# Sums of the softmax inside the attention: all eight blocks of keys summed by ScalarE's accumulator output instead of five

## The chip, the cores and the metric

One core of a Trainium2 chip runs the whole program. The metric is the device time of one execution in microseconds (us). The kernel before takes 2490.59 us, the median of three executions (2490.19 to 2495.9).

## What is computed

The program is one attention layer with its MLP and one two-way Mamba layer behind it, on x of shape (2, 64, 64, 256). The change lies in the attention, where every (b, i, l) with eight heads h of 32 numbers attends over l:

```python
scores = jnp.einsum('bilhd,bljhd->biljh', q, k) / np.sqrt(d_k)
att = jax.nn.softmax(scores, axis=2)
out = jnp.einsum('biljh,bilhd,bljhd->bijhd', att, v1, v2)
```

The softmax runs over l, 64 entries, for each (b, i, j, h). A score is exponentiated after the row's extreme is taken off, the 64 exponentials are summed, and each is multiplied by the inverse of the sum.

## The kernel before

Three stages follow each other: the attention (`block_attention`, to about 1134 us of the span), the MLP, and the Mamba layer (from about 1500 us). The change touches the attention alone.

**Pairs and stretches.** The eight heads are worked in four pairs. Softmax of pair 0 is done beside the projections, ahead of 260 us. From there on the program runs 256 steps, 64 for each pair; a stretch is the 64 steps that form the products of one pair, and m is the number of a step in its stretch (0 to 63). While stretch n (1 to 4) forms the products of pair n - 1, the softmax of pair n is worked between the products; the fourth stretch has products alone. The stretches begin at 260.5, 487.6, 712.8 and 937.7 us of the span.

**A step.** VectorE (DVE) multiplies attention weights with 22 of the 32 numbers of v2, which lie in PSUM (`product`, L330, `av<-att,v2ps`), and GpSimd (POOL) does the other ten, which lie in SBUF (L330, `av<-att,v2sb`). There are two buffers of products (`av[t % 2]`), so a product of step t waits on the semaphore `i_done` until TensorE (PE) has worked step t - 2. TensorE takes the products of a step as two rows (`row`, L509), each in four strips: the first two strips need DVE's product, the third and fourth also POOL's (L505 to L508). There are three banks for the rows; ScalarE (ACT) copies each row out (`evict`, L650), and row r waits until row r - 3 has been copied out (L503).

**The softmax beside it.** The scores of a pair lie in `raw` as 64 columns j, two heads each, of 64 numbers l. They are worked in eight blocks of eight columns (`JK = 8`, `NK = 8`). For block k: DVE finds the least (`least_of`, L380), ACT exponentiates 16 rows of 64 numbers in place (`exps`), DVE has the sums and inverts them (`invert`, L389), POOL multiplies the block by the inverses (`norm`, L351), TensorE turns it in two parts (`turn`, L495) and ACT copies the parts into `att` (`copy_att`, L615).

**Who forms the sums.** `SUMS_BY_ACT = 5` decides it for the pairs 1 to 3. In blocks below it the exponential also gives its sum (L605); from block 5 on ACT only exponentiates (L603) and DVE sums the block (L387), with a semaphore between the sum and the inverse, as it does for all eight blocks of pair 0:

```python
if n == 0 or k >= SUMS_BY_ACT:
    dve.tensor_reduce(rsum[:, js, :], raw[:, js, :, :], AX_X, ALU.add).then_inc(summed, 1)
```

**The order.** Every engine's order is fixed by tables over m. `PER_STEP` gives the columns that ACT exponentiates in a step (2, 1, 2, 1 in steps 13 to 26, then 2, 2, 1 from step 34 to 63), behind that step's two copies, its weights (`build`, L641) and its `copy_att`. From it follow the steps in which DVE works behind its product: the least of blocks 6 and 7 in steps 45 and 50, the inverses of blocks 4 to 7 in steps 43, 48, 53 and 57. POOL's `norm` of a block follows its product one step later (44, 49, 54, 58), and the two turns in the two steps after that. The sums of blocks 5 to 7 stand right ahead of the inverses in steps 48, 53 and 57.

**The rest of a stretch.** In its first steps TensorE forms the scores of the next pair, whose keys SyncE's queue (SP) loads (L242), in one queue with the stores of the results (L260, eight for every two steps) and the loads of v1 and v2 (L251, L247).

Of the kernel before, what the change touches and what calls it, by code (L numbers as in the profile page):

```python
# [112 lines left out]
def block_attention(nc, x, W, qk_dram, v_dram, out_dram):  # L113
# [16 lines left out]
    NK = N // JK  # L130
    STEPS = N
    XN = TOK // CHUNK
    SUMS_BY_ACT = 5
    NX = 4
    TERMS = [(k, xn, wn) for k in range(KT) for xn, wn in SPLIT]
    with ExitStack() as ctx:
# [239 lines left out]
        def _(dve):  # L376
# [6 lines left out]
            def invert(n, k):  # L383
                js = slice(k * JK, (k + 1) * JK)
                dve.wait_ge(exped, n * NK + k + 1)
                if n == 0 or k >= SUMS_BY_ACT:
                    dve.tensor_reduce(rsum[:, js, :], raw[:, js, :, :], AX_X, ALU.add).then_inc(summed, 1)  # L387
                    dve.wait_ge(summed, k + 1 if n == 0 else NK + (n - 1) * (NK - SUMS_BY_ACT) + k - SUMS_BY_ACT + 1)
                dve.reciprocal(rinv[:, js, :], rsum[:, js, :]).then_inc(inverted, 1)  # L389
# [194 lines left out]
        def _(act):  # L584
# [10 lines left out]
            def exps(n, j0, j1):  # L595

                for j in range(j0, j1):
                    if j % JK == 0:
                        act.wait_ge(least_found, n * NK + j // JK + 1)
                    for h in range(2):  # L600
                        a = raw[:, j, h, :]
                        if n == 0 or j >= SUMS_BY_ACT * JK:
                            ins = act.activation(a, a, ACT.Exp, scale=-1.0, bias=least[:, j, h:h + 1])  # L603
# [1212 lines left out]
def build(nc, T, out):  # L1816

    def scratch(name, shape):
        return nc.dram_tensor(name, shape, F32, kind="Internal").ap()

    qk = scratch("qk_t", (2 * E, TOK))
    v = scratch("v", (TOK, 2 * E))
    mixed = scratch("mixed_t", (E, TOK))
    x1 = scratch("x1", (TOK, E))
    by_rows = scratch("by_rows", (TOK, E))
    with nc.cleanup_on_exit():
        block_attention(nc, T["x"], T, qk, v, mixed)
    W = {d: {n[3:]: a for n, a in T.items() if n.startswith(d + "_")} for d in ("mh", "mv")}
    W["mh"]["fc_b"] = T["fc_b"]
    W2 = (W["mh"], W["mv"])  # L1830
    dt_dram = [scratch(n, shape) for n, shape in (("dA_rows", (TOK * NH,)), ("dA_cols", (TOK * NH,)),
                                                  ("dt_raw", (TOK, NH)))]
    with ExitStack() as ctx:
        carried = Carried(nc, ctx)
        with nc.cleanup_on_exit():
            block_mlp(nc, T["x"], mixed, T, x1, W2, carried)
        block_mamba(nc, W2, x1, out, by_rows, carried, dt_dram)
# [39 lines left out]
```

## Time and profile before

| | |
|---|---|
| three executions | 2495.9, 2490.59, 2490.19 us |
| the profiled execution, its own time | 2494.16 us |
| its span, first to last instruction | 2492.3 us |
| mean granted TensorE clock | 0.970 of full |
| busy: TensorE / DVE / ACT / POOL | 2126.9 / 2015.0 / 1287.2 / 1014.1 us |
| sums by DVE (L387) | 17, 1.21 us each |
| exponentials with a sum by ACT (L605) | 240 |
| exponentials without (L603) | 272 |

The profiled execution has 1.9 us around its span. It is 3.6 us above the median of the three. Of the 17 sums by DVE eight belong to pair 0 and nine to pairs 1 to 3. Idle time in the rows is that of the engine just ahead of the instruction, with the engine that ended it.

### The profile page before, as it was taken

To read this page: it belongs to the slowest core of one execution; us is meant where nothing else is said; L and a number is where in the kernel's file an instruction comes from. 1 tells how busy PE (TensorE), PEld (TensorE's weight loads), DVE (VectorE), ACT (ScalarE), POOL (GpSimd) and SP (SyncE) were. 2 spreads that over 40 slices of the span, in tenths; PEclk is the share of its full clock that TensorE was granted. 3 is DMA by queue.
4 is the path that set the end of the run, shared out by engine and by line. 5 is a ranking of instruction groups with operands and counts; after the bars stand their busy time and mean duration, and the time that the engine had idled before them with its cause. 6 is when DMAs were issued, how large, how long until landed. Compare 5 with 4: busy or idle time off the path is not lost. (4 is left out here: it accounts for less than half of the span.)

```text
span 2492.3 us, 42420 instructions
## 1 busy us (share of the span) xinstructions
PE 2126.9 (85%) x16632; PEld 1389.7 (56%) x16632; DVE 2015.0 (81%) x2393; ACT 1287.2 (52%) x2690; POOL 1014.1 (41%) x513
## 2 busy tenths in 40 slices
PE   8999866776677766665999978999999999999998
PEld 7877411231132211113777756777777777777776
DVE  4426699979988999994777767888888888888886
ACT  3337567657756764541232334555555555555553
POOL 1103699979988999991110001111112111111111
PEclk9999999989999999998999998999999999999999
DMA  7668322124121212103332215232222323333332
GB/s 236 232 211 249 90 61 36 28 52 85 20 51 28 36 19 40 25 12 86 95 96 78 87 39 111 69 73 71 69 75 72 80 77 89 93 94 92 85 77 60
DMA packets 302502, 204.43 MB, mean 82 GB/s; under 512 B 202720, under 2 KB 280032, under 8 KB 297696
## 3 DMA queue, kind: packets, MB, share of 16 engines
q1 hardware_dynamic: 293600, 168.17, 27.8%
q0 software_dynamic: 8704, 33.56, 3.7%
q8 instruction: 132, 2.16, 0.4%
q14 instruction: 66, 0.54, 0.1%
HBM read 133.76 MB, written 67.90 MB: 81 GB/s over the span
## 5 line engine op out<-in xcount | busy, mean ns | idle before, releaser
L330 DVE TENSOR_TENSOR att_av<-att_att,att_v2ps 128x2816 f32<-128x2816 f32 (+2 forms) x288 | 775.4, 2751 | 53.6 <-PE att_bank L509 52.5
L330 POOL TENSOR_TENSOR att_av<-att_att,att_v2sb 128x1280 f32<-128x1280 f32 x256 | 745.2, 2931 | 79.7 <-PE att_bank L509 75.1
L509 PE MATMUL att_bank<-att_av,att_w 128*32 128x512 f32 x4096 | 532.9, 624 | 252.0 <-DVE att_av L330 219.6
L509 PEld LDWEIGHTS att_bank<-att_av,att_w 128*32 128x32 f32 x4096 | 131.2, 111 | 592.7 <-issue 333.3
L650 ACT ACTIVATE att_ev<-att_bank 128x512 f32<-128x512 f32 x512 | 299.0, 596 | 300.1 <-PE att_bank L509 229.9
L1693 DVE SCALAR_TENSOR_TENSOR mb_cv<-mb_bank,mb_cw,mb_cv 128x504 f32<-128x504 f32 (+2 forms) x480 | 343.1, 730 | 126.4 <-ACT mb_cv L1516 121.3
L1336 POOL TENSOR_TENSOR mb_rstd<-mb_ms,mb_neghalf 128x4 f32<-128x4 f32 x32 | 32.3, 1009 | 793.6 <-DVE mb_ms L1737 793.6
L1397 PE MATMUL mb_bank<-mb_xT_hi,dt_win_hi 128*128 128x512 f32 x576 | 241.7, 420 | 36.8 <-DVE mb_cv L1693 35.4
L1455 PE MATMUL mb_bank<-mb_wf,mb_y 128*128 128x256 f32 x1024 | 245.1, 387 | 0.6 <-DVE mb_y L1733 0.6
L1397 PE MATMUL mb_bank<-mb_xT_lo,dt_win_hi 128*128 128x512 f32 x576 | 229.0, 398 | 0.0
L1397 PE MATMUL mb_bank<-mb_xT_hi,dt_win_lo 128*128 128x512 f32 x576 | 228.7, 397 | 0.0
L1455 PEld LDWEIGHTS mb_bank<-mb_wf,mb_y 128*128 128x128 f32 x1024 | 187.8, 191 | 50.4 <-issue 26.8
L1516 ACT ACTIVATE mb_cv<-mb_bank,mb_cw 128x512 f32<-128x512 f32 x160 | 110.5, 690 | 202.4 <-PE mb_bank L1397 198.2
L1397 PEld LDWEIGHTS mb_bank<-mb_xT_hi,dt_win_hi 128*128 128x128 f32 x576 | 108.9, 189 | 88.7 <-DVE mb_cv L1693 61.9
L1702 DVE TENSOR_TENSOR_SCAN mb_S<-mb_dAb,mb_inj 128x512 f32<-128x512 f32 x128 | 152.5, 1212 | 0.0
L1329 POOL TENSOR_TENSOR mb_inj<-mb_diag,dt_dt 128x512 f32<-128x512 f32 x128 | 130.0, 1047 | 33.8 <-DVE mb_S L1702 33.7
L1397 PEld LDWEIGHTS mb_bank<-mb_xT_hi,dt_win_lo 128*128 128x128 f32 x576 | 109.1, 189 | 26.5
L1536 ACT ACTIVATE mb_xc<-mb_cv,mb_cb 128x512 f32<-128x512 f32 x128 | 92.0, 718 | 57.8 <-DVE mb_cv L1693 57.8
L1397 PEld LDWEIGHTS mb_bank<-mb_xT_lo,dt_win_hi 128*128 128x128 f32 x576 | 109.3, 190 | 21.3
L919 PE MATMUL mlp_bank<-mlp_hT,mlp_w 128*128 128x512 f32 x256 | 117.8, 598 | 0.0
L931 PE MATMUL mlp_bank<-mlp_w,mlp_hid 128*128 128x256 f32 x512 | 116.0, 379 | 0.2 <-ACT mlp_hid L993 0.2
L1444 PEld LDWEIGHTS mb_bank<-mb_S,mb_xtok 64*64 64x64 f32 x4096 | 106.7, 136 | 14.2 <-issue 11.3
(182 smaller groups left out, 3326.1 us busy)
## 6 DMA issues: line engine op xcount, KB each, us to landing
att_xin<-in_x SPq DMA_DIRECT2D x32, 512.0 KB, 4.4
qk_t<-att_qk POOLq DMA_DIRECT2D x16, 1024.0 KB, 5.1
v<-att_vs POOLq DMA_DIRECT2D x16, 1024.0 KB, 5.2
mixed_t<-att_ev SPq DMA_DIRECT2D x1024, 8.0 KB
mb_dAb<-dA_rows SPq DMA_DIRECT2D x32, 512.0 KB, 5.7
mb_dAb<-dA_cols SPq DMA_DIRECT2D x32, 512.0 KB, 6.1
att_q<-qk_t SPq DMA_DIRECT2D x8, 1024.0 KB, 9.8
att_kb<-qk_t SPq DMA_DIRECT2D x128, 64.0 KB, 2.1
```

What stands on the lines that cost most here:

```text
L330: return eng.tensor_tensor(av[t % 2][:, :, d0:d1, :], a.unsqueeze(2).broadcast_to((P, 2, d1 - d0, N)), v2.unsqueeze(1).broadcast_to((P, 2, ...
L509: mm = pe.matmul(bank[r % NB][s * M:(s + 1) * M, :], w[i // WB % 2][:, i % WB, s, :], av[r // 2 % 2][:, i % 2, s * STRIP_D:(s + 1) * STRIP ...
L650: act.activation(ev[e % 2][:, i % EB, :], bank[(c * N + i) % NB][:, :], ACT.Copy).then_inc(o_copied, 1)
L919: mm = pe.matmul(HID_[m][:, :], w1[:, k, m * P:(m + 1) * P], hT[u][:, k, :], start=(k == 0), stop=(k == KT - 1))
L931: mm = pe.matmul(OUT_[t // 2][:, (t % 2) * E:(t % 2 + 1) * E], hid[:, k, t * P:(t + 1) * P], w2[:, k, :], start=(i == 0), stop=(i == FT - 1))
L1329: pool.tensor_tensor(inj[:, p], diag[:, :].unsqueeze(1).broadcast_to((P, NH, L)), dtt[way(c)][:, c % NCHUNK * PAIR + p, :].unsqueeze(2).br ...
L1397: mm = pe.matmul(PR_[b][:, :], win_[w][:, k, col:col + P], xT_[x][:, k, :], start=(n == 0), stop=(n == 3 * KT - 1))
L1444: mm = pe.matmul((YA_, YB_)[half][q][h2 * HD:(h2 + 1) * HD, col:col + L], xtok[r, p, h * HD:(h + 1) * HD], S[r, p, h * L:(h + 1) * L], sta ...
L1455: mm = pe.matmul(YA_[t // 2][:, (t % 2) * E:(t % 2 + 1) * E], y[:, m, t * P:(t + 1) * P], wf[way(c)][:, m, :], start=(m == 0), stop=(m == ...
L1516: act.activation(cv[:, m, :], PR_[j % 2][:, :], ACT.Copy, scale=cw[way(c)][:, m, TAPS - 1:TAPS])\
L1693: dve.scalar_tensor_tensor(out=dst, in0=src, scalar=cw[way(c)][:, m, TAPS - 1 - back:TAPS - back], in1=dst, op0=ALU.mult, op1=ALU.add)\
L1702: dve.tensor_tensor_scan(S[:, p, :], dAb[:, p, :], inj[:, p].rearrange("p h t -> p (h t)"), 0.0, ALU.mult, ALU.add).then_inc(scanned, 1)
```

## The change

The constant goes from 5 to 8. For pairs 1 to 3 the condition on `k` is then never met, so DVE sums no block of theirs; `exps` takes its other branch for every column. Pair 0 is as before.

```diff
-    SUMS_BY_ACT = 5
+    SUMS_BY_ACT = 8
```

The instructions of DVE in the later half of a stretch (a least is L380, a product L330, a sum L387, an inverse L389), as the difference of the two kernels; the same stands in each of the first three stretches:

```order
 L380 TENSOR_REDUCE att_least<-att_raw 128x16
 L330 TENSOR_TENSOR att_av<-att_att,att_v2ps 128x2x1408 x3
-L387 TENSOR_REDUCE att_rsum<-att_raw 128x16
 L389 RECIPROCAL att_rinv<-att_rsum 128x16
 L330 TENSOR_TENSOR att_av<-att_att,att_v2ps 128x2x1408 x2
 L380 TENSOR_REDUCE att_least<-att_raw 128x16
 L330 TENSOR_TENSOR att_av<-att_att,att_v2ps 128x2x1408 x3
-L387 TENSOR_REDUCE att_rsum<-att_raw 128x16
 L389 RECIPROCAL att_rinv<-att_rsum 128x16
 L330 TENSOR_TENSOR att_av<-att_att,att_v2ps 128x2x1408 x4
-L387 TENSOR_REDUCE att_rsum<-att_raw 128x16
 L389 RECIPROCAL att_rinv<-att_rsum 128x16
```

Three sums leave each stretch, nine in all, with their semaphores; nothing else of DVE moves, and the inverse is now the instruction that waits for ACT's exponentials.

The instructions of ACT around the first column of block 5, in steps 41 and 42 of the first stretch, before:

```order
L615 ACTIVATE att_att<-att_x 128x128x4
L605 ACTIVATE att_raw,att_rsum<-att_raw,att_least 128x64 x2
L650 ACTIVATE att_ev<-att_bank 128x512 x2
L603 ACTIVATE att_raw<-att_raw,att_least 128x64 x4
L650 ACTIVATE att_ev<-att_bank 128x512 x2
```

and in the changed kernel:

```order
L615 ACTIVATE att_att<-att_x 128x128x4
L605 ACTIVATE att_raw,att_rsum<-att_raw,att_least 128x64 x2
L650 ACTIVATE att_ev<-att_bank 128x512 x2
L605 ACTIVATE att_raw,att_rsum<-att_raw,att_least 128x64 x4
L650 ACTIVATE att_ev<-att_bank 128x512 x2
```

Each of the 48 exponentials of blocks 5 to 7 in a stretch takes the other form in its old place, 144 in all. The orders of TensorE, POOL and SP are the same in both kernels.

## Rows read from the trace of the kernel before

**Rows 1.** Busy time of each engine by windows: stretch 3 (columns named first):
```profile
core 0: us, PE busy (x) PEld busy (x) DVE busy (x) ACT busy (x) POOL busy (x), PEclk, DMA share, GB/s
712.80:937.70 224.90, 165.15 (x1344) 58.67 (x1344) 206.97 (x92) 150.16 (x409) 200.49 (x73) 0.95 0.20 36
```
**Rows 2.** The same view: steps 45 to 58 of stretch 3; a half-clock window:
```profile
874.20:922.50 48.30, 31.23 (x248) 9.60 (x248) 48.20 (x24) 33.35 (x85) 47.44 (x19) 1.00 0.12 21
471.50:475.00 3.50, 3.15 (x16) 0.86 (x20) 3.20 (x2) 0.60 (x1) 2.91 (x2) 0.51 0.06 13
```
**Rows 3.** DVE in order of time, stretch 3: an inverse alone, one with sum:
```profile
871.06 0.24 DVE L389 RECIPROCAL att_rinv<-att_rsum 128x16 f32<-128x16 f32 x1
871.22 6.02 DVE L330 TENSOR_TENSOR att_av<-att_att,att_v2ps 128x2816 f32<-128x2816 f32 x2
...
887.28 1.21 DVE L387 TENSOR_REDUCE att_rsum<-att_raw 128x16 f32<-128x1024 f32 x1
...
888.69 6.02 DVE L330 TENSOR_TENSOR att_av<-att_att,att_v2ps 128x2816 f32<-128x2816 f32 x2
```
**Rows 4.** POOL in order of time, stretch 3, from step 53:
```profile
901.01 5.93 POOL L330 TENSOR_TENSOR att_av<-att_att,att_v2sb 128x1280 f32<-128x1280 f32 x2 [0.81 <-PE att_bank L509]
...
920.29 1.90 POOL L351 TENSOR_TENSOR att_raw<-att_raw,att_rinv 128x1024 f32<-128x1024 f32 x1
922.16 20.59 POOL L330 TENSOR_TENSOR att_av<-att_att,att_v2sb 128x1280 f32<-128x1280 f32 x7
```
**Rows 5.** Stretch 3: POOL's step 27 behind a norm, DVE's step 29:
```profile
815.60 2.91 POOL L330 TENSOR_TENSOR att_av<-att_att,att_v2sb 128x1280 f32<-128x1280 f32 x1
...
820.52 9.21 DVE L330 TENSOR_TENSOR att_av<-att_att,att_v2ps 128x2816 f32<-128x2816 f32 x5 [0.60 <-PE att_bank L509]
```
**Rows 6.** Stretches 1 to 3: POOL's waits, POOL's step 59, DVE's 61:
```profile
444.63 11.61 POOL L330 TENSOR_TENSOR att_av<-att_att,att_v2sb 128x1280 f32<-128x1280 f32 x4 [0.99 <-PE att_bank L509]
471.50 2.91 POOL L330 TENSOR_TENSOR att_av<-att_att,att_v2sb 128x1280 f32<-128x1280 f32 x1
478.36 3.08 DVE L330 TENSOR_TENSOR att_av<-att_att,att_v2ps 128x2816 f32<-128x2816 f32 x1
676.09 5.92 POOL L330 TENSOR_TENSOR att_av<-att_att,att_v2sb 128x1280 f32<-128x1280 f32 x2 [0.86 <-PE att_bank L509]
697.26 2.93 POOL L330 TENSOR_TENSOR att_av<-att_att,att_v2sb 128x1280 f32<-128x1280 f32 x1
703.52 3.08 DVE L330 TENSOR_TENSOR att_av<-att_att,att_v2ps 128x2816 f32<-128x2816 f32 x1
928.44 3.08 DVE L330 TENSOR_TENSOR att_av<-att_att,att_v2ps 128x2816 f32<-128x2816 f32 x1
```
**Rows 7.** Stretch 1: DVE from step 60, behind the half clock:
```profile
475.36 13.45 DVE L330 TENSOR_TENSOR att_av<-att_att,att_v2ps 128x2816 f32<-128x2816 f32 x7 [0.66 <-PE att_bank L509]
```
**Rows 8.** ACT, stretch 3: exponentials with a sum, and four without:
```profile
860.65 0.34 ACT L605 ACTIVATE att_raw<-att_raw,att_least 128x64 f32<-128x64 f32 x1
860.89 0.19 ACT L605 ACTIVATION_READ_ACCUMULATOR att_raw<-att_raw,att_least 128x1 f32 x1
...
861.65 0.33 ACT L605 ACTIVATE att_raw<-att_raw,att_least 128x64 f32<-128x64 f32 x1
...
884.55 1.05 ACT L603 ACTIVATE att_raw<-att_raw,att_least 128x64 f32<-128x64 f32 x4
```
**Rows 9.** The start of stretch 3: SP's queue, and DVE's step 6:
```profile
716.35 6.23 SPq L260 DMA_DIRECT2D mixed_t<-att_ev  x8
722.69 3.16 SPq L247 DMA_DIRECT2D att_v2in<-v  x2
725.89 6.14 SPq L242 DMA_DIRECT2D att_kb<-qk_t  x8
...
738.55 3.09 DVE L330 TENSOR_TENSOR att_av<-att_att,att_v2ps 128x2816 f32<-128x2816 f32 x1 [7.24 <-PE att_bank L509]
```
**Rows 10.** DVE, stretch 3: the inverse of block 3 and its wait:
```profile
854.83 0.25 DVE L389 RECIPROCAL att_rinv<-att_rsum 128x16 f32<-128x16 f32 x1 [1.64 <-ACT att_raw L605]
```

## The prediction
> **What bounds the kernel now.** The chain of waits comes first: it ends in the Mamba stage and says nothing of the attention, where the change lies, so the attention is read by itself, from windows of each engine's busy time and from the instructions in order of time.
>
> In the windows the reader is to see which engine has no air. Over the whole of stretch 3 DVE is busy 206.97 of 224.90 us and POOL 200.49; ACT has 150.16 [rows 1]. Most of what DVE lacks lies in the first steps. In steps 45 to 58, which hold the three sums, DVE is busy 48.20 of 48.30 us: it is the bound there, and each microsecond taken from it would be a microsecond of the stretch if nothing else stood close. But POOL is busy 47.44 of the same 48.30 [rows 2]. It has the same 14 products, and three norms. So the question is not what a sum costs, but how soon POOL takes DVE's place.
>
> In the order of time the reader is to see that DVE follows itself without a gap, and POOL too, but for one wait of 0.81 us in step 53 [rows 4]. In the first and second stretch it is also one wait, 0.99 and 0.86 [rows 6]. These are the only slack that POOL has between the inverse of block 5 and step 59.
>
> **The change, part by part.**
>
> *Nine sums leave DVE.* From the start of a sum to the product behind its inverse it is 887.28 to 888.69, 1.41 us; where ACT forms the sum, the inverse and its way to the product take 871.06 to 871.22, 0.16 [rows 3]. A sum with its semaphore therefore costs 1.25 us, and nine of them 11.25; three in each stretch are 3.75. That is the upper end of what the removal can give, and only where DVE is what ends last. The eight sums of pair 0 stay.
>
> *POOL then ends last.* POOL's last norm (block 7) comes behind its product 58 and takes 1.90 us; product 59 begins at 922.16 in stretch 3 [rows 4]. DVE's product 61 goes into the buffer of product 59, so it waits until TensorE has worked step 59, and that needs POOL's product 59. What this way takes is seen at step 27, which also follows a norm: POOL ends at 815.60 + 2.91 = 818.51, and DVE's step 29 starts at 820.52 behind a wait of 0.60 for TensorE: 2.01 us [rows 5]. There the sums are already ACT's, so these rows show on a small scale what I expect behind block 7.
>
> Without sums DVE could begin product 61 of stretch 3 at 928.44 - 3.75 = 924.69 [rows 6]. POOL can come forward by its 0.81 at most, since all else in its row is work: product 59 then begins at 921.35, ends 2.92 later (the mean of the two in rows 6) at 924.27, and step 61 begins at 926.28. That is 2.16 us earlier than now, not 3.75. In stretch 2 it is 697.26 - 0.86 + 2.93 + 2.01 = 701.34 against 703.52, 2.18 earlier. In stretch 1 it is 471.50 - 0.99 + 2.91 + 2.01 = 475.42 against 478.36, 2.94 earlier [rows 6]. The larger number of stretch 1 has a cause: behind its third sum TensorE's granted clock is 0.51 from 471.5 to 475.0, its level of 1.2 GHz [rows 2], and DVE's step 60 waits 0.66 us for TensorE [rows 7]. TensorE had stood still while DVE summed. I take it that this stretch of half clock does not come back, since the stand becomes shorter; if it does, stretch 1 gives about 2.2.
>
> Behind step 61 the gain holds. POOL's seven products from 59 on take 20.59 us, 2.94 each, against 3.01 of DVE's (6.02 for two), and POOL's row has no further norm until step 20 of the next stretch; DVE is the bound again [rows 3, 4].
>
> *144 exponentials give their sums.* Four without a sum take 1.05 us, so with 0.34 for one they follow each other by 0.24. With a sum they begin at 860.65 and, three later, at 861.65: 0.33 [rows 8]. So one costs 0.10 more as a lower bound, 14 us over all and 4.7 in a stretch; the upper bound counts the whole read of the accumulator, 0.19, which is 27 and 9.1. I take the lower, because it is measured from start to start with the reads between. In steps 45 to 58 ACT is free for 48.30 - 33.35 = 14.95 us [rows 2]. The change takes away 4.7 of that by work and up to 3.75 by a shorter stretch; 6.5 are left, and about 2 at the upper bound. On the path I count zero. If this cover were gone, ACT's copies of the rows would come late. A row waits for the copy of the third row before it, so a copy may be late by about a step before TensorE stands.
>
> *The inverse now waits for ACT.* The sum waited on the same exponentials before, and its 1.21 us and semaphore came between. The last exponentials of blocks 5, 6 and 7 are in steps 46, 51 and 55, the inverses in 48, 53 and 57: two products, some 6 us, lie between. I count zero; the other end is in the rivals.
>
> *Other engines.* TensorE, POOL and SP issue the same instructions in the same order. POOL's norm waits for an inverse that is earlier than before. No DMA is added. What is late next is POOL, as above.
>
> *The sum.* 2.94 + 2.18 + 2.16 = 7.3 us. The profiled execution took 2494.16 us and would take 2486.9. It stands 3.6 above the median of the three shown; on the median of 2490.59 the same 7.3 give **2483.3 us**.
>
> *A rule against the row.* POOL at 47.44 of 48.30 is what cuts 11.25 down to 7.3 [rows 2]. The Trainium skill (Perfetto Trace Analysis, Identifying the Most-Contended Engine) advises to find the engine with the highest occupancy and to optimize that one first. By that reading DVE, at 48.20, is the one to relieve and the whole 11.25 would come off; the rows say that the second engine is 0.8 us behind the first, and I go by them.
>
> **The rivals.**
>
> *POOL does not bind.* If POOL's products or norms ran ahead in some way that the rows do not show, for instance quicker without a sum of DVE beside them, all 11.25 and the 0.7 of the half clock would come: 2490.6 - 12.0 = 2478.6. For it: DVE is the busiest. Against it: steps 27 to 29, where DVE waits for exactly this with no sum beside [rows 5]. The rule of the Trainium skill named above (Perfetto Trace Analysis) points this way. Chance 0.10.
>
> *The next stretch takes the gain back.* In the first steps of stretch 3 SP's queue has eight stores, then the load of v2, then the keys, and DVE's step 6 waits 7.24 us until TensorE has the scores behind it [rows 9]. If these loads landed at a time of their own, what stretches 1 and 2 gain would be waited away, and only stretch 3, which has products alone behind it, would keep its 2.2: 2488.4. For it: the wait is far larger than the gain, and half-clock windows may fall otherwise there. Against it: the loads stand behind the last stores of the stretch, which wait for the last rows, so they should move forward with them. Chance 0.18.
>
> *Slower: the inverse stands for ACT.* In stretch 3 the inverse of block 3, which ACT sums, stands 1.64 us until the exponentials are done [rows 10]. If ACT, with 0.10 more for each exponential, fell behind so that all nine inverses stood so long, DVE would lose 14.8 us against 11.25 gained; POOL's slack would be of no use, since it too waits for the inverses, and the kernel would take 2490.6 + 3.5 = 2494.1. It decides when ACT is over two steps late at the end of a block; from a loss of 1.25 for each block on the change is no gain. For it: the wait of 1.64 is there today, with ACT's sums. Against it: 14.95 us of idle in the same steps [rows 2]. Chance 0.06.
>
> **How the numbers follow.** The forecast (7.3 us, with half-clock windows that come or go at the edges, which move it by 2 either way) has 0.66, the rivals 0.10, 0.18 and 0.06. The range reaches from the first rival, 2478.5, to somewhat above the second, 2489.0; it leaves out about 0.15. About 0.3%, 7.5 us, is what a measurement of this kernel can tell from no change. The forecast lies 0.2 us inside it, so its 0.66 are split nearly evenly, a little more to no change: 0.31 faster, 0.35 same. With the first rival faster has 0.41, and with the second rival same has 0.53; I move 0.03 from same to faster, for half-clock windows that may go in the other stretches too: 0.44 and 0.50. Slower is the third rival, 0.06.
>
> **What would show it.** Right: 8 sums by DVE instead of 17; in steps 49 to 58 DVE without sums; POOL without its waits in steps 51 to 53; a wait of DVE for TensorE of about 1.5 us in step 61 of each stretch; stretch 3 about 2.2 us shorter; exponentials of blocks 5 to 7 spaced 0.33. Wrong: no wait in step 61 (the first rival), a longer wait in steps 5 to 9 of stretches 2 and 3 (the second), inverses that wait for ACT (the third).

## The result, and the profile after

The changed kernel takes 2487.07 us, the median of 12 executions (2485.33 to 2491.61); beside it the kernel before took 2495.39 (2490.19 to 2497.6). The ratio is 0.9969, with a 95% interval of 0.9961 to 0.9978: by it 7.7 us less, between 5.5 and 9.7 (the two medians differ by 8.3). The forecast was 7.3 less. On two further occasions the same kernel gave a ratio of 0.9968 and 0.9963.

The profiled execution took 2488.98 us, 5.2 less than the one of before; its span is 2487.2. The page after, engines' busy time and the group of ACT's exponentials with a sum:

```profile
PE 2141.8 (86%) x16632; PEld 1396.7 (56%) x16632; DVE 2003.4 (81%) x2384; ACT 1298.0 (52%) x2834; POOL 1012.7 (41%) x513
...
L605 ACT ACTIVATE att_raw<-att_raw,att_least 128x64 f32<-128x64 f32 x384 | 128.5, 338 | 0.8
```

All 384 exponentials of pairs 1 to 3 give their sums now, 240 before; DVE has nine instructions less and 11.6 us less of work, ACT 10.8 us more.

DVE in order of time, stretch 3, answers to [rows 3, 6]:

```profile
882.81 0.24 DVE L389 RECIPROCAL att_rinv<-att_rsum 128x16 f32<-128x16 f32 x1
882.97 6.02 DVE L330 TENSOR_TENSOR att_av<-att_att,att_v2ps 128x2816 f32<-128x2816 f32 x2
...
911.13 0.25 DVE L389 RECIPROCAL att_rinv<-att_rsum 128x16 f32<-128x16 f32 x1
911.30 9.02 DVE L330 TENSOR_TENSOR att_av<-att_att,att_v2ps 128x2816 f32<-128x2816 f32 x3
921.52 9.21 DVE L330 TENSOR_TENSOR att_av<-att_att,att_v2ps 128x2816 f32<-128x2816 f32 x5 [1.21 <-PE att_bank L509]
931.20 1.22 DVE L330 TENSOR_TENSOR att_av<-att_att,att_v2ps 128x1024 f32<-128x1024 f32 x1 [0.46 <-ACT att_v2ps L632]
932.63 14.07 DVE L330 TENSOR_TENSOR att_av<-att_att,att_v2ps 128x1024 f32<-128x1024 f32 x6 [0.22 <-ACT att_v2ps L632]
```

The reader is to see three things. The inverse of block 5 goes by in 0.16 us (882.81 to 882.97), where it was 1.41 with the sum. Product 61, at 921.52, has a wait of 1.21 us for TensorE that was not there. And the first two pieces of the next stretch wait 0.46 + 0.22 us for ACT's copy of v2.

POOL over the same time, answers to [rows 4]:

```profile
901.27 1.96 POOL L351 TENSOR_TENSOR att_raw<-att_raw,att_rinv 128x1024 f32<-128x1024 f32 x1
903.14 11.65 POOL L330 TENSOR_TENSOR att_av<-att_att,att_v2sb 128x1280 f32<-128x1280 f32 x4
914.68 1.97 POOL L351 TENSOR_TENSOR att_raw<-att_raw,att_rinv 128x1024 f32<-128x1024 f32 x1
916.54 29.27 POOL L330 TENSOR_TENSOR att_av<-att_att,att_v2sb 128x1280 f32<-128x1280 f32 x10
```

The wait of 0.81 is gone and nothing else has taken its place: POOL works from one row into the next. Product 59 ends near 919.5, and DVE's product 61 starts 2.0 us later, the way that [rows 5] showed.

Between the two stands TensorE's step 59:

```profile
917.46 1.05 PE L509 MATMUL att_bank<-att_av,att_w 128*32 128x512 f32 x4 [0.71 <-ACT att_ev L650]
919.57 1.91 PE L509 MATMUL att_bank<-att_av,att_w 128*32 128x512 f32 x12 [1.05 <-POOL att_av L330]
```

TensorE works the first four matmuls of the step, which need DVE's product alone, then stands 1.05 us until POOL's product 59 is there, and is done at 921.48; DVE's product 61 starts at 921.52.

The windows of busy time, first steps 45 to 58 of stretch 3, answers to [rows 2]; then 405 to 521 us, which holds the place of the half clock of before:

```profile
869.70:914.24 44.54, 33.39 (x248) 10.05 (x248) 44.54 (x20) 36.44 (x129) 44.54 (x17) 1.00 0.13 23
...
405.00:521.00 116.00, 90.78 (x740) 33.14 (x732) 106.76 (x45) 78.68 (x233) 107.71 (x39) 1.00 0.20 37
```

The 14 steps take 44.54 us instead of 48.30, which is the three sums less; in them DVE and POOL are both busy all of the time, and ACT still has 8.1 us free. The granted clock stays at its full level, 2.4 GHz, through the end of stretch 1.

### The profile page after: what moved, and what is told of

Its sections match the earlier page's. It is cut to its first block and busy times, and to the rows that moved or that the text cites. A ratio compares the mean times of both kernels' runs of the same rounds, so it can differ in the third digit from the quotient of the medians.

```text
span 2487.2 us, 42555 instructions
## 1 busy us (share of the span) xinstructions
PE 2141.8 (86%) x16632; PEld 1396.7 (56%) x16632; DVE 2003.4 (81%) x2384; ACT 1298.0 (52%) x2834; POOL 1012.7 (41%) x513
## 3 DMA queue, kind: packets, MB, share of 16 engines
q8 instruction: 132, 2.16, 0.4%
## 5 line engine op out<-in xcount | busy, mean ns | idle before, releaser
L330 DVE TENSOR_TENSOR att_av<-att_att,att_v2ps 128x2816 f32<-128x2816 f32 (+2 forms) x288 | 775.5, 2749 | 59.5 <-PE att_bank L509 56.9
L330 POOL TENSOR_TENSOR att_av<-att_att,att_v2sb 128x1280 f32<-128x1280 f32 x256 | 744.6, 2936 | 73.7 <-PE att_bank L509 69.6
L509 PE MATMUL att_bank<-att_av,att_w 128*32 128x512 f32 x4096 | 546.9, 618 | 233.4 <-DVE att_av L330 190.2
L509 PEld LDWEIGHTS att_bank<-att_av,att_w 128*32 128x32 f32 x4096 | 136.7, 111 | 581.0 <-issue 283.4
L605 ACT ACTIVATE att_raw<-att_raw,att_least 128x64 f32<-128x64 f32 x384 | 128.5, 338 | 0.8
```

The costliest lines, as they stand in the source:

```text
L330: return eng.tensor_tensor(av[t % 2][:, :, d0:d1, :], a.unsqueeze(2).broadcast_to((P, 2, d1 - d0, N)), v2.unsqueeze(1).broadcast_to((P, 2, ...
L509: mm = pe.matmul(bank[r % NB][s * M:(s + 1) * M, :], w[i // WB % 2][:, i % WB, s, :], av[r // 2 % 2][:, i % 2, s * STRIP_D:(s + 1) * STRIP ...
```

## Experiments

Theory A is the prediction's: behind the sums DVE meets POOL's last norms. Theory B lets each sum count by itself, theory C lets ACT's sums take back a part, theory D puts DVE's wait on TensorE or ACT themselves. The whole time has a spread of some 2 us in its ratio, so each kernel is also read by what its steps 46 to 65 take: from the start of DVE's product 46 to that of product 1 of the next stretch, worked out from the starts in each trace (before, stretch 3: 878.29 to 941.08). Ratios are against the kernel before on the same chip.

| kernel | ratio (95% interval) | steps 46 to 65 in stretches 1, 2, 3 | sum |
|---|---|---|---|
| before | 1 | 63.55, 62.81, 62.79 | 189.2 |
| both sums | 1.0007 (0.9996 to 1.0017) | 63.70, 62.80, 62.88 | 189.4 |
| ACT sums to block 5 | 0.9985 (0.9977 to 0.9993) | 61.98, 61.54, 62.33 | 185.9 |
| ACT sums to block 6 | 0.9983 (0.9973 to 0.9993) | 61.07, 60.83, 61.06 | 183.0 |
| the same again | 0.9973 (0.9963 to 0.9984) | 61.66, 61.72, 60.87 | 184.2 |
| the changed kernel | 0.9969 (0.9961 to 0.9978) | 61.74, 61.68, 60.82 | 184.2 |
| the same again | 0.9968 (0.9959 to 0.9978) | 61.72, 61.65, 60.83 | 184.2 |
| and again | 0.9963 (0.9950 to 0.9977) | 61.00, 60.80, 60.98 | 182.8 |
| no sums | 0.9976 (0.9965 to 0.9988) | 61.70, 60.80, 60.80 | 183.3 |
| short norm of block 7 | 0.9962 (0.9950 to 0.9975) | 60.26, 60.18, 59.36 | 179.8 |
| norm of block 7 by ACT | 0.9954 (0.9942 to 0.9966) | 59.97, 59.66, 59.02 | 178.7 |
| norms of 2 and 7 by ACT | 0.9949 (0.9936 to 0.9962) | 59.93, 59.06, 59.99 | 179.0 |

### Two of the three sums

```diff
-    SUMS_BY_ACT = 8
+    SUMS_BY_ACT = 7
```

> Blocks 5 and 6 summed by ACT, block 7 by DVE as before, so that 6 of the 9 sums are gone. Theory A (POOL's norms, which come behind products 54 and 58, are what DVE meets once its sums are gone): the sum of block 7 lies in time that DVE would wait in step 61 anyway, so this kernel takes what the changed kernel takes, about 7 us less than before (5 to 9), and DVE's wait in step 61 shrinks from 1.21 us to under 0.3. Theory B (each sum is worth its own 1.25 us less what ACT loses): two thirds of the gain, about 5 us less than before, and the wait in step 61 as long as now.

DVE of this kernel, stretch 3, in order of time:

```profile
909.93 1.21 DVE L387 TENSOR_REDUCE att_rsum<-att_raw 128x16 f32<-128x1024 f32 x1
911.17 0.25 DVE L389 RECIPROCAL att_rinv<-att_rsum 128x16 f32<-128x16 f32 x1
911.34 18.20 DVE L330 TENSOR_TENSOR att_av<-att_att,att_v2ps 128x2816 f32<-128x2816 f32 x8
930.02 1.22 DVE L330 TENSOR_TENSOR att_av<-att_att,att_v2ps 128x1024 f32<-128x1024 f32 x1 [0.48 <-ACT att_v2ps L632]
```

The sum of block 7 stands in step 57, and the products behind it run on without a wait: it lies in the time that the changed kernel waits. The steps take 183.0 us, no more than the changed kernel's 182.8 to 184.2, as A says and B does not. The whole time does not follow: 4 us less than before (1.7 to 6.7), where A wanted 5 to 9 and B about 5. So it was run again beside the changed kernel:

> Blocks 5 and 6 summed by ACT, block 7 by DVE, once more, now beside the changed kernel. In steps 46 to 65 it was not behind the changed kernel (183.0 us over three stretches against 184.2), yet its whole time was 4 us below before where the changed kernel's is 8. Theory A: the last sum is worth nothing, the two times are within 2 us of each other, and the difference came of the steps that the change does not touch. Theory B: the last sum is worth 3 to 4 us outside of these steps, and the difference stands again.

> The changed kernel beside the one above and the one below: 6 to 9 us less than before; steps 46 to 65 take 184.2 us over three stretches; what differs from run to run lies in steps 1 to 45, with the half-clock windows.

With the last sum put back the kernel took 2491.72 us (2487.51 to 2494.24), the changed kernel 2488.3 (2487.66 to 2491.67), with intervals that overlap. The medians are 3.4 us apart, as theory B of this run expected (3 to 4), and not within the 2 of its theory A. In the steps there is again no loss (184.2 against 182.8 in one, 184.2 in two profiles of the changed kernel), so the last sum is worth nothing there.

A part of the difference can be found in the traces, far from the edit. Near the end of the Mamba stage TensorE is at its half clock, 1.2 GHz, for 10.2 us in both profiles of this kernel (2466.0 to 2476.2 in the first), but for 6.8 us in the three of the changed kernel (2466.7 to 2473.5 in the first) and the one of before; TensorE's last matmuls come 1.8 and 1.9 us later for it. The profiles of "no sums" and of the two kernels with norms by ACT have the same 10.2 us. Why the clock falls for longer in some kernels, and whether it does so in each of their executions, these runs do not show.

### One of the three sums

```diff
-    SUMS_BY_ACT = 8
+    SUMS_BY_ACT = 6
```

> Block 5 alone goes to ACT, blocks 6 and 7 are summed by DVE: 3 of the 9 sums are gone. Theory A: DVE does not meet POOL yet, the three sums count in full, 3 x 1.25 = 3.75 us less than before, half of what the changed kernel gains for a third of its sums; no wait of DVE in steps 57 and 61. Theory B: a third of the gain, about 2.5 us.

The time is 3.7 us less than before (1.7 to 5.7), which holds A's 3.75 and B's 2.5 alike. The steps decide: they give 3.3, where a third of what the changed kernel gains in them would be 1.6 to 2.1. In stretch 2, where DVE waits for TensorE in neither kernel, the gain is 1.27 us: the first sum of the stretch counts in full. In stretch 3 a wait of 0.68 us for TensorE in step 60 takes part of it back; in stretch 1 the wait of 0.66 that stood before is gone.

### ACT's sums alone, and no sums at all

Both sums: ACT's exponentials of blocks 5 to 7 fill a tile that nobody reads, and DVE sums as before.

```diff
-                        if n == 0 or j >= SUMS_BY_ACT * JK:
+                        if n == 0:
                             ins = act.activation(a, a, ACT.Exp, scale=-1.0, bias=least[:, j, h:h + 1])
+                        elif j >= SUMS_BY_ACT * JK:
+                            ins = act.activation(a, a, ACT.Exp, scale=-1.0, bias=least[:, j, h:h + 1],
+                                                 accum_out=spare[:, j, h:h + 1])
```

> ACT's exponentials of blocks 5 to 7 give their sums too, into a tile that nobody reads, and DVE sums the blocks as before: the cost of the 144 sums on ACT by itself. Theory A: no change from before, within 2 us; ACT is busy some 10 us longer over all and its copies come late by under 1 us. Theory C: 2 to 4 us slower than before.

Steps 45 to 58 of stretch 3 in this kernel, by windows:

```profile
876.86:925.28 48.42, 32.67 (x248) 9.62 (x248) 48.32 (x23) 36.87 (x130) 47.04 (x18) 0.96 0.12 21
```

ACT is busy 3.5 us longer in the same 14 steps than in the kernel before [rows 2], and they take 48.42 us instead of 48.30. The ratio is 1.0007, no change within its interval; but the interval reaches from 1.0 us less to 4.2 more, so that the whole time alone does not exclude theory C. The steps 46 to 65 take 189.4 us instead of 189.2.

No sums: ACT without, DVE without.

```diff
-                if n == 0 or k >= SUMS_BY_ACT:
+                if n == 0:
```

> Leaves out the sums of blocks 5 to 7 of pairs 1 to 3: ACT exponentiates without them, DVE does not sum either, and the inverses are taken of the sums that pair 0 left. So the 9 sums of DVE are gone and ACT has none of the 144 sums. Theory A: ACT's sums cost nothing, so this takes what the changed kernel takes within 1 us, about 7.5 us less than before, with the same wait of 1.2 us in step 61. Theory C (ACT's sums take back a part of the 11.25 us): it is 2 to 4 us quicker than the changed kernel, 10 to 12 less than before, and the wait in step 61 is shorter.

DVE of this kernel, stretch 3:

```profile
916.59 9.21 DVE L330 TENSOR_TENSOR att_av<-att_att,att_v2ps 128x2816 f32<-128x2816 f32 x5 [1.21 <-PE att_bank L509]
926.26 1.22 DVE L330 TENSOR_TENSOR att_av<-att_att,att_v2ps 128x1024 f32<-128x1024 f32 x1 [0.46 <-ACT att_v2ps L632]
```

With no sum anywhere DVE waits the same 1.21 us in step 61 and the same 0.46 at the turn of the stretch, and the steps take 183.3 us, as in the changed kernel. The time, 6.0 us less than before (3.0 to 8.7), is not below the changed kernel's, where C wanted 10 to 12 less. Theory C falls: in these steps no cost of ACT's sums is to be seen.

### The last norm, shorter, and on another engine

> The changed kernel once more, for its spread and beside the two below. By theory A DVE waits 1.2 us for TensorE in step 61 of each stretch and about 0.7 us for ACT's copy of v2 in step 0 of the next (before 0.21); steps 46 to 65 of a stretch take about 61.4 us on average, against 63.1 before; the whole is 5 to 9 us less than before.

The changed kernel beside the two below gave 0.9968. Its waits are those expected; in its third profile the wait of 0.8 us in step 57 of stretches 1 and 2 is below 0.1 us, and its steps are 1.4 us shorter.

```diff
-                v = raw[:, k * JK:(k + 1) * JK, :, :]
+                w_ = 1 if n and k == NK - 1 else JK
+                v = raw[:, k * JK:k * JK + w_, :, :]
...
```

> The changed kernel with POOL's norm of block 7 in pairs 1 to 3 cut to one of its eight columns (leaves out the norm of the other seven), so that POOL has about 1.5 us less ahead of product 59. Theory A (POOL's last norm is what DVE meets): DVE's wait of 1.21 us in step 61 goes, and with it the longer wait in step 0 of the next stretch; steps 46 to 65 take some 1.5 us less than in the changed kernel, 4 to 5 us over three stretches. Theory D (DVE waits in step 61 for TensorE's or ACT's own lateness, not POOL's): the waits stay as they are and the time does not change.

DVE of the kernel with the short norm, stretch 3:

```profile
907.52 18.14 DVE L330 TENSOR_TENSOR att_av<-att_att,att_v2ps 128x2816 f32<-128x2816 f32 x8
925.96 1.22 DVE L330 TENSOR_TENSOR att_av<-att_att,att_v2ps 128x1024 f32<-128x1024 f32 x1 [0.30 <-ACT att_v2ps L633]
```

One row of eight instructions runs through where the changed kernel waits in step 61; the wait at the turn falls from 0.46 to 0.30. The steps take 179.8 us, 4.4 less than in the changed kernel, as A says. D falls. The whole time is 0.9962 of before, by the ratios 1.5 us less than the changed kernel on the same chip; A wanted 4 to 5, and the spread covers that as well as no gain.

Then the norm of block 7 on ACT, in its right place and whole:

```diff
-                if n < PAIRS and m in NORM_AT:
+                if n < PAIRS and m in NORM_AT and NORM_AT[m] < NK - 1:
                     norm(n, NORM_AT[m])
...
+            def norm_by_act(n, half):
+                act.wait_ge(inverted, n * NK + NK)
+                j0 = N - JK + half * JB
+                for j in range(j0, j0 + JB):
+                    for h in range(2):
+                        ins = act.activation(raw[:, j, h, :], raw[:, j, h, :], ACT.Copy, scale=rinv[:, j, h:h + 1])
+                ins.then_inc(normed_act, 1)
...
+                if n < PAIRS and m in (57, 58):
+                    norm_by_act(n, m - 57)
```

> The changed kernel with the norm of block 7 of pairs 1 to 3 done by ACT instead of POOL, in two halves of eight multiplications behind its work of steps 57 and 58, where it has no exponentials. Theory A: POOL reaches product 59 about 1.9 us earlier, DVE's wait in step 61 goes; ACT needs about 2.2 us for each half, less than its idle time there, so the wait in step 0 falls too: 4 to 5 us less than the changed kernel, 11 to 13 less than before. If ACT's copies come late by it, DVE waits in steps 60 to 62 and half of this is lost.

DVE of this kernel, stretch 3, in order of time:

```profile
906.09 19.37 DVE L331 TENSOR_TENSOR att_av<-att_att,att_v2ps 128x2816 f32<-128x2816 f32 x9
925.64 14.07 DVE L331 TENSOR_TENSOR att_av<-att_att,att_v2ps 128x1024 f32<-128x1024 f32 x6 [0.18 <-ACT att_v2ps L643]
```

and ACT in the same steps:

```profile
909.31 2.02 ACT L618 ACTIVATE att_raw<-att_raw,att_rinv 128x64 f32<-128x64 f32 x8
911.23 1.05 ACT L661 ACTIVATE att_ev<-att_bank 128x512 f32<-128x512 f32 x2
912.18 2.01 ACT L618 ACTIVATE att_raw<-att_raw,att_rinv 128x64 f32<-128x64 f32 x8
914.10 1.06 ACT L661 ACTIVATE att_ev<-att_bank 128x512 f32<-128x512 f32 x2
```

DVE has no wait in step 61, and the one at the turn is back at 0.18. ACT does the norm in two times 2.0 us and its copies follow without idle time. The steps take 178.7 us, 5.5 less than the changed kernel's and 10.5 less than before. The time is 0.9954 of before, 11.5 us less (8.5 to 14.5): quicker than both kernels, by 4.3 us in the medians than the changed kernel on the same chip.

A second norm, that of block 2, was moved in the same way, to steps 31 and 32:

```diff
+        BY_ACT = (2, NK - 1)
+        HALVES_AT = {31: (2, 0), 32: (2, 1), 57: (NK - 1, 0), 58: (NK - 1, 1)}
```

> The changed kernel with two norms of each pair (blocks 2 and 7) done by ACT, in halves behind its work of steps 31, 32, 57 and 58. Theory A: POOL, 1.9 us less busy from step 32 on, is ahead by step 55, so that DVE's wait of 0.8 us in step 57 of stretches 1 and 2 goes as well; 1 to 2 us less than with block 7 alone on ACT, 12 to 14 less than before. If ACT is too full at the turn of the chunk (steps 30 to 32, with the copies of v2), DVE waits there and nothing is gained on block 7 alone.

The steps take 179.0 us, as with one norm moved. DVE's wait in step 57 went from stretch 2, but stands at 0.80 and 0.84 us in stretches 1 and 3. The ratio, 0.9949, is not to be told from 0.9954. So POOL's earlier start in step 32 is not kept until step 55. It is lost in step 39, as POOL's row of this kernel in stretch 3 shows:

```profile
847.76 2.92 POOL L333 TENSOR_TENSOR att_av<-att_att,att_v2sb 128x1280 f32<-128x1280 f32 x1 [2.54 <-PE att_bank L515]
```

POOL stands 2.54 us for TensorE ahead of product 39, and TensorE's granted clock is 0.50 from 844.1 to 847.5, in step 38. This goes with the waits in step 57 throughout. The nine profiles of kernels in which DVE sums block 7 at most have 27 stretches. In 13 of them DVE waits 0.5 to 0.8 us in step 57, and in all 13 TensorE is at half clock in step 38; none of the ten stretches without half clock there has the wait; in the other four the half clock is there and the wait is at most 0.2 us.

## Why the prediction was right, and where it was not

**The sums.** Right, and to the digit: in stretch 3 product 59 begins 40.42 us behind product 46 (873.82 to 914.24) instead of 44.17 (878.29 to 922.46), 3.75 less. In stretches 1 and 2 of this profile the wait in step 57 takes 0.8 of it.

**POOL ends last.** Right. POOL works without a wait from step 45, and DVE waits 1.21 us in step 61 of every stretch; cutting or moving the norm takes the wait away, and the third sum put back lies inside it. The reading by which the whole 11.25 us come off is not what the traces show: the steps give 4.9 to 6.4 us over the three profiles of the changed kernel. The prediction drew that reading from the rule of the Trainium skill (Perfetto Trace Analysis, Identifying the Most-Contended Engine) to optimize the engine of highest occupancy first. The waits in step 57 of stretches 1 and 2, 0.8 us in two profiles of three, were not foreseen: there DVE meets POOL one norm earlier, behind block 6.

**The sizes.** From product 46 to product 62 the stretches gain 2.32, 1.60 and 2.45 us, against 2.94, 2.18 and 2.16: 6.4 for 7.3. The term of stretch 1 and that of stretch 2 rested on POOL's slack of 0.99 and 0.86 us as the one profile had it, and in the first profile after the change POOL comes to step 46 there 0.6 us behind DVE, where before it was 0.2 ahead. In the third profile, in which POOL is 0.2 to 0.4 us ahead in all three stretches, the gains are 3.04, 2.48 and 2.29, 7.8 in all: the terms hold where POOL comes as it did before. The half clock at the end of stretch 1 did not come back, as forecast: none of the nine profiles named above has any in steps 46 to 65, and the three of kernels in which DVE sums more have it in stretch 1.

**"Behind step 61 the gain holds."** This is the step of the prediction that failed. At the turn to the next stretch DVE waits 0.68 to 0.71 us for ACT's copies of v2 into PSUM, which were 0.21 before: about 0.5 in each stretch, 1.4 in all. The last products of POOL are late: product 62 begins 0.6 to 0.7 us behind DVE's, where before it was 0.2 to 0.6 us ahead of it. So TensorE's rows and ACT's copies of them are late, and the copies of v2 stand behind them in ACT's order, as in stretch 3 of the changed kernel:

```profile
929.38 0.60 ACT L650 ACTIVATE att_ev<-att_bank 128x512 f32<-128x512 f32 x1 [1.49 <-PE att_bank L509]
930.01 1.06 ACT L632 ACTIVATE att_v2ps<-att_v2in 128x512 f32<-128x512 f32 x1
```

The copy of v2 ends at 931.07, and DVE's first piece of the next stretch starts at 931.20. With the norm off POOL the wait is back at 0.20 to 0.23.

**ACT.** Right: within these runs no part on the path, neither by itself nor as what the inverses wait for. In the profile after, the inverses wait 1.4 us for ACT over the attention, in two waits, before 3.1.

**The keys' loads.** The gain was not waited away in the next stretch: in stretch 4, which has products alone, DVE is 6.4 us earlier than before in the first profile. The wait in step 6, whose growth was to be the sign of it, went from 5.15 to 3.19 us in stretch 2 (with 1.10 in step 7, where there was none) and from 7.24 to 5.70 in stretch 3.

**The whole time.** 7.7 us were measured and 7.3 forecast, but the profiles account for less. The three sets of executions of the changed kernel gained 7.7, 8.0 and 9.2 us, and their profiles show 4.9, 4.9 and 6.4 in steps 46 to 65. Some 3 us remain each time, in parts that the forecast put at nothing. Steps 1 to 45 of the three stretches took 488.3 us before and 486.1, 488.5 and 489.6 in the three profiles of the changed kernel, with the same instructions but for the first exponentials of block 5. What these steps take goes with TensorE's half clock: in stretch 3 the six of all twelve profiles that have at most 13.7 us of it there take 158.7 to 159.8 us, the six that have 17.1 or more take 160.8 to 162.9. Over whole executions the mean granted clock was 0.972 to 0.974 in the three sets of the changed kernel and 0.968 in the sets of before beside the experiments. Whether the change brings this about, and how much of the 3 us it is, stays open. That the sum fits the median as closely as it does is partly chance: 1.4 us lost at the turns and some 3 us gained elsewhere were both left out of it.

## What to carry to other kernels

Read the second busiest engine of the stretch before the gain of the first is summed. The cap is how far that engine can come forward, its idle time ahead of the place where the first will meet it (0.81 us in stretch 3), together with the time by which its results lay ahead of the instruction that needs them (there 928.44 - 922.16 - 2.92 - 2.01 = 1.35 us). The length of the way between the two engines, here 2.01 us, is found where the first already waits for the second at some other place of the trace. The gain must then be followed to the end of the stage, over every turn where a third engine's order stands between. Where the cap is met, the next thing to move is work of the engine that set it: here one norm, moved to ACT where ACT was idle, gave some 4 us on top of the change itself.

## What had not been expected of the hardware

POOL's norms of blocks 6 and 7 in stretch 3 take 1.96 and 1.97 us in the changed kernel, 1.91 and 1.90 before; the cause was not sought. ACT multiplies eight rows of 64 numbers by a number for each partition in 2.02 us, 0.25 each, about what an exponential without a sum takes.
